# Perceiver block with a mixture of experts: TensorE's loops over shared tiles and expert blocks turned

### Which function is being tuned?

```python
x = x + xattn(layernorm(x), ctx_1024, ctx_1024, mask)     # 2048 rows of 512
x = x + attn(layernorm(x), Wq, bq, Wk, bk, Wv, bv)
def moe(x):                                                # T = 2048 tokens, H = 512
    tidx, tw = route(x, router_weight, e_bias)             # 4 of 16 experts for each token
    g, u = x @ gate_w[e].T, x @ up_w[e].T                  # 256 wide
    yo = (silu(g) * u) @ down_w[e].T
    routed = sum over the chosen e of tw[e] * yo[e]
    shared = silu(x @ sh_gate_w.T) * (x @ sh_up_w.T) @ sh_down_w.T   # 2 * 256 wide
    return routed + shared
out = x + moe(layernorm(x))
```

### Which lines change?

On TensorE, the gate product of a unit (or block) leaves the head of a round: `begin_unit` and `begin_block` issue it, and each round now ends with that of the next unit or block. The transposes of the first two routed blocks (`x_T(0)`, `x_T(1)`) move into the last shared tile, and so do their splits on ScalarE and VectorE. The last down product of the shared part moves behind the gate product of routed block 0, and the last `add_shared` into VectorE's routed block 0. ScalarE's routed part waits for the stores of the four reused tiles alone (`rows_freed`); GpSimd waits for all of them as before, by two semaphores. The table of experts gets one more bit a word, made by one more small VectorE step.

```diff
             for i in (NT, NT + 1):
                 sp_iter(i, True, False, False, False)
             sp.wait_ge(xT3_stored, 16 * NT)
-            def sp_shared(t, q, more):
+            def sp_shared(t, q, more, stored=out_stored):
                 if more:
                     sp.wait_ge(xl_ready, t + 1)
                     load_x(t + 2, q)
                 sp.wait_ge(acc_ready, t + 1)
-                sp.dma_start(outf[bass.ds(t, 1)].rearrange("o p d -> p (o d)"), acc[:, bass.ds(t, 1), :].rearrange("p o d -> p (o d)")).then_inc(out_stored, 16)
-            for t in range(4):
-                sp_shared(t, t % 2, True)
+                sp.dma_start(outf[bass.ds(t, 1)].rearrange("o p d -> p (o d)"), acc[:, bass.ds(t, 1), :].rearrange("p o d -> p (o d)")).then_inc(stored, 16)
+            for t in range(YR):
+                sp_shared(t, t % 2, True, rows_freed)
             sp.wait_ge(finals_step, F_TABLE)
             load_expert(0)
             load_expert(1)
...
                     pool.wait_ge(rXT_done, g + 1)
                     gather(g)
-            pool.wait_ge(out_stored, 16 * NT)
+            pool.wait_ge(rows_freed, 16 * YR)
+            pool.wait_ge(out_stored, 16 * (NT - YR))
             pool.wait_ge(finals_step, F_TABLE)
             def new_word(k):
...
             act_iter(NT, False, True, True, False)
             act_iter(NT + 1, False, False, True, False)
-            def act_shared(t, q, more, units=range(NSH), part=None):
+            def act_shared(t, q, more, units=range(NSH), part=None, routed=None):
                 for h in units:
                     u = NSH * t + h
                     silu_unit(u, h, GU_done, silu_ready, h_ready, False)
+                    if routed and h == 1:
+                        routed(1, 1)
                     if h == units[0] and more:
                         x_hi(t + 1, 1 - q)
                     h_hi(u, HT_done, hh_ready)
+                    if routed and h == 0:
+                        routed(0, 0)
                     if part is not None:
                         e_split_hi(part + h)
             act_shared(0, 0, True, units=(1,))
...
             with act.Fori(1, NT // 2 - SPLIT_TILES // 2) as k:
                 for q in range(2):
                     act_shared(2 * k + q, q, True)
-            for t in range(NT - SPLIT_TILES, NT):
-                act_shared(t, t % 2, t + 1 < NT, part=NSH * (t - NT + SPLIT_TILES))
-
-
             def rx_hi(b, q):
                 act.wait_ge(rXT_done, b + 1)
                 act.copy(xh[q][:].rearrange("p c n -> p (c n)"), psX[:]).then_inc(rxh_ready, 1)
+
+            for t in range(NT - SPLIT_TILES, NT):
+                act_shared(t, t % 2, t + 1 < NT, part=NSH * (t - NT + SPLIT_TILES), routed=rx_hi if t == NT - 1 else None)
+
             def split_parts(nxt, parts):
...
                     rx_hi(b + 2, q)
                 split_parts(nxt, (1, 2, 3))
             act.wait_ge(finals_step, F_TABLE)
-            rx_hi(0, 0)
-            rx_hi(1, 1)
+            act.wait_ge(h_ready, NSH * NT)
+            act_block(0, 0, True, 2, first=True)
             act.wait_ge(list_loaded, 16)
-            act.wait_ge(out_stored, 16 * NT)
-            act_block(0, 0, True, 2, first=True)
+            act.wait_ge(rows_freed, 16 * YR)
             for b in (1, 2, 3):
                 act_block(b, b % 2, True, act.value_load(split_at[0:1, b:b + 1], min_val=0, max_val=31), second=True)
...
                 step(dve.scalar_tensor_tensor(out=new_four[:], in0=new_two[:, 1::2], scalar=4.0, in1=new_two[:, 0::2], op0=ALU.mult, op1=ALU.add))
                 assert count[0] == F_TABLE, count
-            def dve_shared(t, q, more, pieces=None, part=None):
+            def dve_shared(t, q, more, pieces=None, part=None, routed=None):
                 h_mul(NSH * t, 0, silu_ready, h_ready, HT_done, False)
                 add_shared(t - 1, 1 - q)
                 h_lo(NSH * t, hh_ready, hl_ready)
                 if more:
                     x_lo(t + 1, 1 - q)
+                if routed:
+                    routed(0, 0)
                 if part is not None:
                     e_split_lo(part)
                 if pieces:
                     pieces[0]()
                 h_mul(NSH * t + 1, 1, silu_ready, h_ready, HT_done, False)
+                if routed:
+                    routed(1, 1)
                 h_lo(NSH * t + 1, hh_ready, hl_ready)
                 if part is not None:
                     e_split_lo(part + 1)
...
             with dve.Fori(2, NT // 2 - SPLIT_TILES // 2) as k:
                 for q in range(2):
                     dve_shared(2 * k + q, q, True)
-            for t in range(NT - SPLIT_TILES, NT):
-                dve_shared(t, t % 2, t + 1 < NT, part=NSH * (t - NT + SPLIT_TILES))
-            add_shared(NT - 1, 1)
-
             def rx_lo(b, q):
                 dve.wait_ge(rxh_ready, b + 1)
                 dve.tensor_tensor(xl[q][:].rearrange("p c n -> p (c n)"), psX[:], xh[q][:].rearrange("p c n -> p (c n)").bitcast(F32), ALU.subtract).then_inc(rxl_ready, 1)
+
+            for t in range(NT - SPLIT_TILES, NT):
+                dve_shared(t, t % 2, t + 1 < NT, part=NSH * (t - NT + SPLIT_TILES), routed=rx_lo if t == NT - 1 else None)
             def split_parts(nxt, parts):
                 if type(nxt) is int:
...
             def dve_block(b, q, more, nxt, before, first=False):
                 h_mul(b, q, rsilu_ready, rh_ready, rHT_done, first)
+                if first:
+                    add_shared(NT - 1, 1)
                 split_parts(before, (2, 3))
                 h_lo(b, rhh_ready, rhl_ready)
                 if more:
                     rx_lo(b + 2, q)
                 split_parts(nxt, (0, 1))
-            rx_lo(0, 0)
-            rx_lo(1, 1)
+            dve.wait_ge(HT_done, NSH * NT)
             dve_block(0, 0, True, 2, None, first=True)
             dve_block(1, 1, True, dve.value_load(split_at[0:1, 1:2], min_val=0, max_val=31), 2)
...
             pe.wait_ge(h_ready, 2)
             h_T(HT_done)
-            def pe_shared(t, q, prefix=False):
+            def begin_unit(t, q, h):
+                if h == 0:
+                    pe.wait_ge(xl_ready, t + 1)
+                pe.wait_ge(h_ready, NSH * t + h - 1)
+                gate_up(h, q, *sh(h), GU_done)
+
+            def pe_shared(t, q, prefix=False, routed=None):
                 for h in range(NSH):
                     u = NSH * t + h
-                    if h == 0:
-                        pe.wait_ge(xl_ready, t + 1)
-                    pe.wait_ge(h_ready, u - 1)
-                    gate_up(h, q, *sh(h), GU_done)
+                    if h == 1:
+                        begin_unit(t, q, 1)
                     if h == 0:
                         if prefix:
...
                             pe.wait_ge(acc_ready, t - 1)
                         down(q, *sh(0), True, False)
+                        if routed:
+                            routed(1, 1)
                     pe.wait_ge(h_ready, u + 1)
                     pe.wait_ge(hl_ready, u)
                     h_T(HT_done)
+                    if routed and h == 0:
+                        routed(0, 0)
+            begin_unit(1, 1, 0)
             pe_shared(1, 1, True)
-            with pe.Fori(1, NT // 2) as k:
+            begin_unit(2, 0, 0)
+            with pe.Fori(1, NT // 2 - 1) as k:
                 for q in range(2):
                     pe_shared(2 * k + q, q)
-            pe.wait_ge(hl_ready, NSH * NT)
-            down(1, *sh(1), False, True).then_inc(Y_done, 1)
-
+                    begin_unit(2 * k + q + 1, 1 - q, 0)
+            pe_shared(NT - 2, 0)
+            begin_unit(NT - 1, 1, 0)
             def x_T(b, g):
                 pe.wait_ge(xg_loaded[g], 16 * (b // XG + 1) if type(b) is int else (16 // XG) * (b - g) + 16)
...
                     pe.wait_ge(rxl_ready, b)
                 transposes(psX, x_rows[g], DC, rXT_done)
+
+            pe_shared(NT - 1, 1, routed=x_T)
             def expert_of(b):
                 return pe.value_load(block_expert_i[0:1, bass.ds(b, 1)], min_val=0, max_val=E - 1)
...
                 at = lambda part: (lambda r: wts[:].rearrange("p s h w -> p (s h w)")[:, bass.ds(slot + part * WE + r.start, r.stop - r.start)])
                 return at(0), at(1)
-            def pe_block(b, m, e, before, more=True, first=False):
+            def begin_block(b, m, e):
                 q = m % 2
-
                 pe.wait_ge(rxl_ready, b + 1)
                 pe.wait_ge(e_lo_ready, (e + 1) * CH)
                 gate_up(q, q, *expert(e), rGU_done)
-                if not first:
+
+            def finish_block(b, m, before, more=True, first=False):
+
+                q = m % 2
+                if first:
+                    pe.wait_ge(hl_ready, NSH * NT)
+                    down(1, *sh(1), False, True).then_inc(Y_done, 1)
+                else:
                     pe.wait_ge(rhl_ready, b)
                     if not (type(b) is int and b <= 2):
```

(35 more changed lines are left out.)

### Where does the old version spend its time?

The page is one execution under the profiler, slowest core; times in us unless marked ns, Lnnn a source line. Parts: engine busy times, 40 slices in busy tenths (PEclk is TensorE's granted clock), DMA queues, the critical chain, the costliest instruction groups (busy, mean ns, idle before and its releaser), DMA issues.

```text
span 912.0 us, 16376 instructions
## 1 busy us (share of the span) xinstructions
PE 834.4 (91%) x3984; PEld 604.1 (66%) x3985; DVE 437.0 (48%) x1157; ACT 353.4 (39%) x768; POOL 323.2 (35%) x434
## 2 busy tenths in 40 slices
PE   5999999999999968766999889999999999999982
PEld 3465556655565556555888668778787877877762
DVE  4445556565665576862234443453347333542341
ACT  3334344434434353111223243463357434543351
POOL 1000000000000000077740335657566666666532
PEclk9999999999999998978999989999999999999997
DMA  9887677776877711114221645787669856785653
GB/s 316 303 312 272 247 287 295 298 259 246 306 294 276 260 57 59 35 44 154 70 67 49 236 116 102 132 232 180 114 126 265 201 98 114 191 224 95 110 113 40
DMA packets 42664, 164.02 MB, mean 180 GB/s; under 512 B 8848, under 2 KB 9104, under 8 KB 35856
## 3 DMA queue, kind: packets, MB, share of 16 engines
q1 hardware_dynamic: 24240, 125.40, 38.3%
q0 software_dynamic: 18400, 38.35, 22.4%
HBM read 131.27 MB, written 32.46 MB: 180 GB/s over the span
## 4 chain that ended last, share of the span: by engine, by line
PE 83%; DVE 6%; issue 3%; DMA 3%; ACT 2%; POOL 1%; SPq 0%; DVEq 0%; ACTq 0%; POOLq 0%
PE psQ L1611 15%; PE psO L1611 14%; PE psR L1611 14%; PE psO L1477 6%; PE psS L1470 6%; PE psR L1463 5%; PE psQ L1463 4%; PE psA L1451 4%; PE psB L1451 2%; PE psB L1625 2%; PE psS L1523 2%; PE psO L1539 2%; PE psS L1508 2%; DMA out_dram<-acc 1%; DMA xraw<-xT_dram 1%
## 5 line engine op out<-in xcount | busy, mean ns | idle before, releaser
L1611 PE MATMUL psQ<-wts,xh 128*128 (+1 forms) x424 | 141.9, 417 | 18.6 <-issue 13.3
L1611 PE MATMUL psO<-wts,h_hi_T 128*128 (+1 forms) x420 | 131.3, 394 | 9.4 <-DVE h_lo_T L1088 9.4
L570 POOL TENSOR_TENSOR rstd<-veps,minus_half 128x1 f32<-128x1 f32 x48 | 26.4, 551 | 314.1 <-DVE veps L954 314.1
L1611 PE MATMUL psR<-wts,xh 128*128 (+1 forms) x416 | 136.3, 409 | 0.8 <-issue 0.7
L632 POOL DMA_INDIRECT out_dram<-acc,idxs x73 | 116.8, 1601 | 37.1 <-POOL idxg L625 21.2
L1088 DVE TENSOR_TENSOR h_lo_T<-psB,h_hi_T 128x256 fp32r<-128x256 f32 x105 | 44.4, 423 | 133.9 <-ACT h_hi_T L821 133.9
L1611 PEld LDWEIGHTS psQ<-wts,xh 128*128 128x128 f32 x424 | 79.4, 197 | 37.7 <-issue 22.6
L1611 PEld LDWEIGHTS psO<-wts,h_hi_T 128*128 128x128 f32 x420 | 79.7, 190 | 26.9 <-DVE h_lo_T L1088 8.6
L1611 PEld LDWEIGHTS psR<-wts,xh 128*128 128x128 f32 x416 | 76.2, 193 | 15.7 <-issue 2.3
L1611 PE MATMUL psQ<-wts,xl 128*128 (+1 forms) x212 | 85.6, 404 | 0.0
L1611 PE MATMUL psR<-wts,xl 128*128 (+1 forms) x208 | 82.9, 398 | 0.0
(11 more groups left out here) (251 smaller groups left out, 1379.1 us busy)
## 6 DMA issues: line engine op xcount, KB each, us to landing
ctxT_sb<-in_ctxT_dram SPq DMA_DIRECT2D x16, 2048.0 KB, 8.4
ctx_sb<-in_ctx_dram SPq DMA_DIRECT2D x16, 2048.0 KB, 7.8
raw<-in_ew_dram SPq DMA_DIRECT2D x16, 1536.0 KB, 6.8
acc<-in_x_dram SPq DMA_DIRECT2D x16, 256.0 KB, 8.3
mask_bias<-mask_dram SPq DMA_DIRECT2D x32, 128.0 KB, 2.9
xn_dram<-xn SPq DMA_DIRECT2D x16, 256.0 KB, 6.4
xT_dram<-xT SPq DMA_DIRECT2D x16, 256.0 KB, 2.5
xraw<-xT_dram SPq DMA_DIRECT2D x16, 256.0 KB, 2.8
```

The costliest lines, as they stand in the source:

```text
L1611: ins = pe.matmul(ps[:], a[:, c], w(c), start=first and k == 0, stop=last and k == 3 * chunks - 1)
```

### What were the times without the change?

| | |
|---|---|
| median of 3 runs | 915.52 us |
| profiled execution | 913.7 us |
| its span | 912.0 us |
| TensorE busy | 834.4 us (91%), 3984 matmuls |
| VectorE busy | 437.0 us (48%) |
| ScalarE busy | 353.4 us (39%) |
| GpSimd busy | 323.2 us (35%) |
| mean granted TensorE clock | 0.972 of full speed |
| TensorE in the chain that ended last | 83% of the span |

### What did the forecast say?

TensorE was taken to bound both parts, except at the draining transition. Gains of 7.5 us there and 2 us at the loop ends gave 915.5 - 9.5 = 906.0 us, between 900 and 912.

### Did it help?

Faster: a run takes 2.5% less time than it did.

The changed kernel takes 894.59 us (median of 4 runs, 892.27 to 896.11), the kernel before 915.32 us (median of 4). The ratio on record is 0.9749, with a 95% interval of 0.9729 to 0.9769; the quotient of these two medians is 0.977. The forecast was 906.0 us, with a range of 900 to 912.

The account below looks back on a forecast made before the run.

Parts of the forecast that it names:

- What bounds the kernel: Shared and routed parts: TensorE bounds both where the change touches them, except at their transition, where the pipeline drains.
- The transition: Shared to routed part: ScalarE waits only for four old stores; 13.8 us against 21.3, a gain of 7.5 us.
- two transposes of x and a wait for gathered rows: Transition: x_T(0) and x_T(1), now earlier, add 0.9 us; x_T(0) may stall for the first gathered rows, 1.4 us.
- The two register reads: Transition: two register loads on TensorE at about 0.7 us each, an estimate, add 1.4 us.
- The loop's turn: Loop ends: 12 long matmuls ahead hide more of branch and table read; 2 us back of 13.3 us waits on issue.
- The rest moved as a whole: Behind the transition: everything moves earlier as a whole, since TensorE is the limit there; no separate size.
- The other side: Blocks 0 to 3: GpSimd's scatter wait and crowded splits hold TensorE, register work lengthens loop ends; 917 us, slower chance 0.04.

### Why the gain was twice what was forecast

The main cause of the measured gain is two things of nearly the same size. The first is at the ends of the rounds of TensorE's routed loop (a round is eight blocks of 128 rows): the read of a table word, together with the branch back, no longer holds the array up, because the round now ends behind the twelve matmuls of a gate product. With this turn alone taken back, everything else of the change kept, the kernel took 909.01 us beside 916.94 us of before, where the changed kernel took 894.59 beside 915.32: 12.8 us of the gain were lost by the medians, 11.1 us in the trace. The second is at the transition to the routed experts: ScalarE no longer waits for the last store of the shared part. With that wait alone put back, and with it VectorE's last addition that the store needs, the kernel took 905.28 us beside the same 916.94: 9.1 us were lost by the medians, 8.9 us in the trace. Together that is 21.9 us by the medians, against a gain of 20.7, and 20.0 us in the traces, against 19.2 us that before and after differ by over the same part of the kernel; a trace's figure holds to about 1 us.

**What bounds the kernel.** It was said that TensorE bounds both parts and that the pipeline drains between them. That held. After the change TensorE is busy for 39.99 of the 40 us from 580 to 620 us, where it was 39.17.

**The transition, forecast at 7.5 us.** The mechanism was right, and the size nearly: 21.3 us of before less 12.2 now make 9.1 us. From the end of the shared part's last transposes of h to the gate product of the third routed block it now takes 10.1 us. To this come two transposes of x and a wait for gathered rows that now lie ahead of it, forecast at 0.9 and 1.4 us; they took 1.1 and 0.95 us. The two register reads in the stretch were put at 1.4 us, on top of 10.1 us of work (the terms given for that work add up to 10.04). They cost about half: ahead of the second routed block 0.24 us of idle time and a gate product of 3.06 us instead of 2.75, and behind the stretch one of 2.90 us. With ScalarE's wait for all stores put back, TensorE stood idle for 7.5 us and then ran a gate product in 4.71 us, 8.9 us in all. The other moves at this place were not tried one by one; with the wait put back they did not save the kernel from the drain.

**The loop's turn, forecast at 2 us: this is the step that failed.** The prediction said that twelve long matmuls, instead of the short transposes, now stand ahead of each loop's end, so that more of the branch and the table read is hidden, and of 13.3 us of waits on issue it expected 2 us back, without a row for that share. The mechanism was the right one and the term was mis-sized: it is 11.1 us. The waits on issue came with a first gate product 0.25 us longer, so each of the nine ends of rounds in the loop cost 1.0 to 1.4 us. After the change seven of them cost about 0.1 us or less, and the other two 0.5. The tenth wait, on the way out of the loop, shrank from 4.2 to 2.5 us. No row had been read on how long the sequencer (the unit that works through branches and table reads and passes the matmuls on to the array) needs at the end of a round, and how far ahead of the array it is there, its lead. The trace of before had both: it took 1.8 us from the branch to the next matmul, 2.1 us where the read was slow, and its lead was 1.0 us. Hiding is then a matter of 0.8 to 1.1 us more lead. After the change the lead is 2.2 us.

**Where the lead comes from.** That twelve long matmuls hide the read is not because their 2.75 us of run time are simply added to the lead. With the round cut behind three of them (0.69 us of run time) the lead stayed at 1.0 us, and the kernel gained only 1.1 us over one with none ahead of the cut; with six it was 1.4 us, with twelve 2.2. The sequencer needs time of its own: by its records 0.4 us to compute where the expert's weights lie, and then 1.05 us for the twelve matmuls with their weight loads, 0.09 us each. What is left of the run time is the lead that is won, nothing for three matmuls and about 1.15 us for twelve. The Trainium skill, page "TensorE: Matmul & The Clock Gate", section "Wait — 56ns, not 53.3ns?", gives about 62 ns of the sequencer's time for a MATMUL with hardware decode off. If a weight load costs as much, that is 0.12 us for the pair, an estimate from that page; the 0.09 us of this trace is less, and the measurement decides. No run here shows which way of decoding was in use. The lead is lost at the wait for h, where the sequencer stands until VectorE has written it: with the branch and the read moved ahead of that wait, behind the down product and the transposes of x, the sequencer came to the branch 2.2 us before the array was through with them, and the round's end cost 0.3 us (median), where it costs 1.0 with reads as short and the round cut ahead of the gate product.

**Branch or table read.** The prediction named both together. With the round cut ahead of the gate product, and the read alone taken a few blocks earlier, seven rounds gave back 1.0 us each; 0.3 us stayed for the branch. In the records a taken branch takes 0.21 to 0.22 us, the table read 0.30 us at the least, and the register arithmetic behind it 0.15 us. The Trainium skill, page "Advanced Engine Details and Errata", section "Control Flow Timing", puts a compare-and-branch at about 108 ns; the trace has twice that for the branch back of this loop, and the measurement decides.

**The rest moved as a whole.** That was said and held: TensorE's last two waits, for VectorE's weight split and for the low part of h, are 1.65 and 1.49 us, against 1.78 and 1.48 us before.

**The other side.** The way to a slower kernel was that GpSimd's first scatter, which still waits for all stores, and the splits of experts 2 and 3 would crowd the first blocks. It did not happen: from gate to gate, the third and the fourth routed block took 5.15 and 4.76 us, against 4.77 us in the loop.

What stays open: some reads of the table take 0.5 to 0.85 us instead of 0.3, in five of the eight traces and not at the same rounds in each, and no run shows why. Two ends of rounds keep 0.23 and 0.24 us of idle time after the change, also unexplained. Turning the loop over the shared tiles was not tried by itself. A round of it, four units, took 17.41 us after and 17.47 us before (starts of the gate products near 481 and 498 us, and 480 and 497 us), so it is worth less than half a microsecond in all.

### What carries over to other kernels?

At the end of a loop's round, compare two times in the trace: what the sequencer needs from the branch to the next instruction for its engine (branch, table reads, arithmetic), and how far ahead of the engine it is when it reaches the branch. If the first is longer, the difference is lost in every round; put the branch and the reads behind a long run of work without waits, or ahead of the wait that takes the lead away, or read the table some blocks early. And where one stage follows another, look for a wait on all stores of the first stage: if only a few old ones protect what is reused, wait for those alone.

### What did the runs show of the hardware?

- A read of one 4-byte word from on-chip memory into a register of TensorE's sequencer took 0.30 to 0.35 us in most records, but 0.40 to 0.63 us in five of the ten before the change, and 0.85 us at most. With the arithmetic behind it, it held the array up by 1.0 us a round.
- A branch back over eight blocks, with the read moved away, cost the array 0.3 us.
- The sequencer spent 0.09 us on a matmul with its weight load, which ran for 0.23 us. Run time in the queue helped only as far as it exceeded the sequencer's own work: three more matmuls ahead of the branch brought no lead, and six 0.4 us.
- The clock added to the price of an idle stretch of TensorE: behind 7.5 us of idle time it was granted at 0.60 of full speed for 6 us, and the gate product there took 4.71 us, against 3.06 us without the stretch.
